# VectorE's fourth residual add placed directly behind its gate

## The edit

In VectorE's turn, residual 3 of tile `i - 5` stood after the shift of the head scores, seven operations behind its own gate (gate 1 and residual 1, the inverse and the context of the causal attention, statistics and variance of norm 2, the shift). It now stands directly behind its gate. The order of everything else, the waits and the buffers stay.

```diff
@@ turn(i, have) of VectorE
                 if have(5):
                     t = i - 5
                     gate(t, 3)
+                    residual(t, 3)
                 if have(2):
                     t = i - 2
                     gate(t, 1)
@@
                 if have(3):
                     t = i - 3
                     heads_shift(t)
-                if have(5):
-                    t = i - 5
-                    residual(t, 3)
                 if have(2):
                     t = i - 2
                     centre(t, 2)
```

## The program it belongs to

```python
# block 0 (T = 32, D = 144, H = 16 heads of 9)
mod = silu(c) @ Wa + ba                      # six vectors of D for each sequence
sh_msa, sc_msa, g_msa, sh_mlp, sc_mlp, g_mlp = split(mod, 6, axis=1)
x = x + g_msa[:, None, :] * attn(modulate(ln(x), sh_msa, sc_msa))      # causal, over t      residual 0
x = x + g_mlp[:, None, :] * (silu(modulate(ln(x), sh_mlp, sc_mlp) @ W1 + b1) @ W2 + b2)     # residual 1
# block 1
ada = silu(c) @ ada_w + ada_b
qkv = modulate(layernorm(x), ...) @ qkv_w + qkv_b
attn = softmax(einsum('nthd,ntkd->nthk', q * scale, k))                # 16 x 16 heads of one row
x = x + gate_msa[:, None, :] * (einsum('nthk,ntkd->nthd', attn, v) @ proj_w + proj_b)       # residual 2
x = x + gate_mlp[:, None, :] * (gelu(modulate(layernorm(x), ...) @ fc1_w + fc1_b) @ fc2_w + fc2_b)  # residual 3
```

## Baseline

| | |
|---|---|
| three runs | 217.34, 217.42, 218.3 us; median 217.42 |
| profiled execution: its own time, span | 217.01 us, 215.2 us |
| PE (TensorE matmul) busy | 167.2 us, 78% |
| DVE (VectorE) busy | 150.7 us, 70% |
| POOL (GpSimd) busy | 107.5 us, 50% |
| ACT (ScalarE) busy | 86.7 us, 40% |
| chain that ended last, shares | PE 44%, DVE 26%, POOL 17%, issue 7%, ACT 3% |
| POOL's idle time before its add for norm 3, at 96.94, 117.68, 138.36, 157.18 and 175.27 us | 1.12, 1.11, 1.05, 1.03 and 1.80 us |
| granted TensorE clock, 72 to 171 us; 171 to 187 us; 187 to 215 us | 1.00; 0.79; 0.76 |

### Profiler output for the unedited kernel

The page is one execution under the profiler, slowest core; times in us unless marked ns, Lnnn a source line. Parts: engine busy times, 40 slices in busy tenths (PEclk is TensorE's granted clock), DMA queues, the critical chain, the costliest instruction groups (busy, mean ns, idle before and its releaser), DMA issues.

```text
span 215.2 us, 5485 instructions
## 1 busy us (share of the span) xinstructions
PE 167.2 (78%) x2176; PEld 126.7 (59%) x2176; DVE 150.7 (70%) x398; ACT 86.7 (40%) x195; POOL 107.5 (50%) x183
## 2 busy tenths in 40 slices
PE   7598679699697898969796978796779577438383
PEld 2355458559446766956694668566557445427272
DVE  7612361478699898869977997799699859675401
ACT  2265513524524625841773197237125304421001
POOL 5110110146497299249905990796479369581100
PEclk9799857979969999999999999999999958957859
DMA  6932559999800000000000000000000000000000
GB/s 170 246 137 63 146 189 233 282 235 230 172 2 3 3 0 3 2 17 0 3 3 14 3 0 3 15 3 2 16 1 2 0 17 0 2 13 3 14 0 14
DMA packets 8477, 12.15 MB, mean 56 GB/s; under 512 B 1539, under 2 KB 7171, under 8 KB 8451
## 3 DMA queue, kind: packets, MB, share of 16 engines
q1 hardware_dynamic: 8196, 11.73, 21.4%
q10 hardware_dynamic: 254, 0.07, 0.1%
HBM read 10.98 MB, written 0.81 MB: 55 GB/s over the span
## 4 chain that ended last, share of the span: by engine, by line
PE 44%; DVE 26%; POOL 17%; issue 7%; ACT 3%; POOLq 0%; ACTq 0%; DVEq 0%
POOL pa L244 8%; PE bank_a L922 7%; PE bank_f L1029 5%; PE bank_e L1007 5%; POOL rstd L360 5%; DVE pq L236 3%; PE bank_f L994 3%; DVE X L623 3%; PE bank_f L1007 3%; PE bank_s L906 3%; PE bank_b L994 3%; DVE bank_d L696 3%; PE bank_e L1016 3%; DVE st L588 2%; POOL ve L358 2%
## 5 line engine op out<-in xcount | busy, mean ns | idle before, releaser
L358 POOL TENSOR_TENSOR ve<-mv,epst 128x1 f32<-128x1 f32 x32 | 7.6, 239 | 89.1 <-DVE mv L592 88.9
L236 POOL TENSOR_TENSOR pq<-QKV 128x288 f32<-128x288 f32 x48 | 39.0, 845 | 1.2 <-ACT QKV L486 1.2
L244 POOL TENSOR_TENSOR pa<-P,QKV 128x288 f32<-128x288 f32 x48 | 38.3, 820 | 2.6 <-ACT P L490 2.6
L696 DVE TENSOR_REDUCE bank_d<-pa 128x36 f32<-128x576 f32 x32 | 23.5, 741 | 2.2 <-POOL pa L244 2.0
L670 DVE TENSOR_REDUCE s<-pq 128x64 f32<-128x576 f32 x32 | 23.4, 730 | 1.1 <-POOL pq L236 1.0
L360 POOL TENSOR_TENSOR rstd<-ve,mhalf 128x1 f32<-128x1 f32 x32 | 20.5, 640 | 2.5
L1029 PE MATMUL bank_f<-wp,y 32*32 32x144 f32 (+1 forms) x320 | 12.2, 296 | 10.9 <-DVE X L623 10.9
L617 DVE TENSOR_TENSOR bank_f<-bank_f,MOD 128x144 f32<-128x144 f32 x16 | 5.0, 314 | 20.9 <-PE bank_f L1007 10.7
L994 PE MATMUL bank_f<-xmT,w1m 128*128 128x128 f32 x64 | 15.1, 324 | 3.1 <-ACT QKV L486 1.8
L1029 PEld LDWEIGHTS bank_f<-wp,y 32*32 32x32 f32 (+1 forms) x320 | 9.5, 109 | 12.2 <-DVE X L623 12.0
L601 DVE SCALAR_TENSOR_TENSOR bank_d<-X,mv,MOD 128x144 f32<-128x144 f32 x32 | 11.8, 376 | 6.3 <-ACT MOD L425 5.7
(11 more groups left out here) (130 smaller groups left out, 402.5 us busy)
## 6 DMA issues: line engine op xcount, KB each, us to landing
MOD<-kept SPq DMA_DIRECT2D x16, 216.0 KB, 5.9
MOD<-kept SPq DMA_DIRECT2D x16, 108.0 KB, 3.4
MOD<-kept SPq DMA_DIRECT2D x24, 54.0 KB, 3.5
wa<-in_wa SPq DMA_DIRECT2D x4, 270.0 KB, 5.4
w<-in_dn SPq DMA_DIRECT2D x2, 360.0 KB, 6.7
w1m<-in_up SPq DMA_DIRECT2D x2, 288.0 KB, 6.0
out<-X SPq DMA_DIRECT2D x8, 72.0 KB, 1.6
X<-in_x SPq DMA_DIRECT2D x1, 432.0 KB, 6.7
```

The source lines that it names most:

```text
L236: return engine.tensor_tensor(pq[:, hs], q.unsqueeze(2).broadcast_to([P, n, H, HD]), k.unsqueeze(1).broadcast_to([P, n, H, HD]), ALU.mult)
L244: return engine.tensor_tensor(pa[:, hs], p.unsqueeze(2).broadcast_to([P, n, HD, H]), v.unsqueeze(1).broadcast_to([P, n, HD, H]), ALU.mult)
L358: nc.gpsimd.tensor_tensor(ve[i][:], mv[i][:, 1:2], epst[:], ALU.add).then_inc(S[f"pool_ve{i}"], 1)
L696: nc.vector.tensor_reduce(o1[:, hs], pa[:, hs], axis=AX.X, op=ALU.add).then_inc(S["dve_o1"], 1)
```

## A guess before measuring

The prediction took a chain through residual 3, project1, VectorE and GpSimd as the bound, GpSimd's idle time limiting the gain: 4.3 + 1.4 + 0.2 = 5.9 us, so 217.4 - 5.9 = 211.5 us, range 209.4 to 213.8 us.

## Timing with the edit

New time over old: 0.9557, so faster.

The changed kernel took 0.9557 of the time of the kernel before (95% interval 0.952 to 0.9595). On 217.42 us that is 207.8 us, 9.6 us less; the range forecast ended at 209.4 us. The ratio compares the shorter executions of each kernel, 208.0 to 208.1 us against 217.3 to 218.3 us; over all executions side by side the medians were 210.7 against 217.86 us, 7.2 us less. The profiled execution took 213.83 us, with TensorE's clock low at its end; everything up to 165 us may be read from it, and a later trace serves for the tail.

A forecast was written before the change was run, and what follows sets the result against it.

The forecast's parts named there:

- Main cause: TensorE's project1, held by residual 3, would start at about 133.9 instead of 135.40, 1.5 us earlier; 5.9 us in all.
- GpSimd as the bound of each turn: GpSimd's idle time ahead of norm 3's add is all a full turn can win: 1.12, 1.11, 1.05, 1.03, together 4.3 us.
- The residual costs nothing where VectorE idles: Residual 3 (0.30 us) fits into VectorE's 1.35 us idle behind gate 3 and delays nothing.
- first turn of the tail: Turn at 175 us: 1.80 us idle less 0.3 us for residual 3 ahead of gate 1, about 1.4 us gained.
- a better granted clock in the tail could add some: In the tail, where the granted clock was 0.79, a better one could add to the gain; no size given.
- The strongest counter-case: If gate 1 and the causal context, not project1, carried the chain: 0.34 us added in each of seven turns, 219.8 us.

## Afterwards

### Why the direction was right and the size too small

**Main cause: shown.** The kernel is faster because the last residual add of a tile, now directly behind its gate on VectorE, releases the next tile's second attention projection (`project1`) on TensorE some 1.5 us earlier in each full turn. The forecast named this cause and priced it at 5.9 us in all. With the new order of VectorE kept, but the projection held back to its old point by two extra waits, the four full turns (cut on TensorE from MLP 0's product of tile 2 to that of tile 7) took 97.61 us, against 97.18 before and 92.43 to 92.58 in every trace that had the move in them. The release is the gain; VectorE's emptier stretch is none. Holding the projection back also brought back GpSimd's idle time ahead of the fourth norm's add, 1.12 to 1.21 us a turn; the matmuls that stand behind the projection in TensorE's list were held with it and are not separated from it.

**GpSimd as the bound of each turn: right.** The forecast took not the projection's 1.5 us but GpSimd's idle 1.03 to 1.12 us ahead of the fourth norm's add, 4.3 us for four turns. That idle time vanished and the stretch became 4.66 us shorter, 1.1 to 1.2 us per turn; in two further runs of the changed kernel it was 4.60 and 4.64 us. Of the 0.35 us above the forecast, 0.23 us are GpSimd's operation behind that add (`rstd`, 2.68 us over the four turns before, 2.45 us after), shorter in each turn.

**The residual costs nothing where VectorE idles: right.** It fits into a hole of 1.35 us, of which 1.01 us were left. In the first turn of the tail, where VectorE has no hole, a cost of 0.3 us was forecast: with both tails at full clock GpSimd's add for the third norm came 0.26 us later in the turn.

**The first turn of the tail, forecast at 1.4 us and 0.2 us more up to the next projection: mis-sized, as it stood on a row at low clock.** Unfilled, the stretch from MLP 0's product of tile 7 to the projection of tile 6 shrank by 2.4 us (19.08 to 16.68). With matmuls put into TensorE's idle time in both kernels, so that both ran at a clock of 1.00, it shrank by 1.09 us (17.87 to 16.78): GpSimd's next score products stood 0.89 us earlier in the turn, and the next residual, no longer behind the score shift, gave the other 0.20. The 1.80 us of idle time read from the trace held some low clock: in that turn the projection took 2.22 us in place of 1.43, and at full clock GpSimd idled 1.03 us there, as in a full turn. The other 1.3 us go with the clock. Before, it was 0.78 from this turn's projection on; with the move made for tiles 0 to 3 alone it was 0.67, and there TensorE's slow matmuls of MLP 1 carried the chain and the stretch took 19.17 us. In four traces with the move made for this turn the clock was 0.88 to 1.00, and at 0.88 the stretch was still 16.67 us. So the move and the higher clock came together in this turn; why the clock stood higher stays open.

**The step that failed: "a better granted clock in the tail could add some", left without a price, with a range of 2 us around the sum.** The low clock cost the kernel before 5.06 us of its tail in its trace (46.95 us, 41.89 when filled). The changed kernel lost from 3.7 to 8.0 us in its traces (44.48, 48.69 and 48.73 us, 40.77 filled). The rows of before showed a tail at 0.79 and 0.76; the runs show that this is a term of several us, and that it can go either way from one execution to the next. The range left it out.

**Where the 9.6 us are.** At one clock the three stretches gave 5.76 us, against 5.9 forecast. That they agree so well is in part luck: the full turns gave 0.35 us more and the tail's turn 0.5 us less than their terms. Of the 9.6 us measured, the traces of 215.2 and 207.4 us show 4.64 in the full turns, 2.41 in the turn behind them, 0.69 in a start-up that varies from 69.1 to 72.1 us over all traces, and 0.06 at the end. The other 1.8 us can't be read from a trace, as the changed kernel's executions of 206.2 to 206.3 us of span left none. They seem to go with the clock of the executions compared, which is not shown by a trace: the kernel before also took 215.6 us, at a mean clock of 0.920 in place of 0.905 in its trace, and the changed kernel's shortest execution, 207.9 us at 0.925, is 7.6 us below that. Over all executions the medians lay 7.2 us apart (210.7 and 217.86 us), and 5.8 us in a second comparison (214.15 and 219.9 us).

The Trainium skill, "TensorE: Matmul & The Clock Gate", section "What's actually happening", tells of a clock with two states, 1.2 and 2.4 GHz, set by how busy TensorE has lately been, and of a monitor that runs free of the kernel's start, so that one program meets it at different points. The traces agree as to the two levels and the difference between executions: the same matmuls of one program took 1.43 us at 1.00 (2.4 GHz) in one execution and 2.62 us at 0.50 (1.2 GHz) in another. Filling TensorE's idle time brought the tail to 1.00 up to 200 us. That the monitor runs free of the kernel's start is not shown by any run here.

**The strongest counter-case, 219.8 us if the gate and the causal attention's context behind the moved residual carried the chain, didn't come.** No trace shows a full turn longer for it.

### What to carry to other kernels

Where an engine reads a buffer that the next tile's matmuls will overwrite, place the last reader directly behind its own input, above all where its engine idles there: here an add of 0.3 us, parked behind seven others, held TensorE for 1.5 us a turn. Price the release at the smallest slack along the way to the engine that bounds the turn (GpSimd's 1.1 us), not at the wait that vanishes. Where the tail's granted clock is below 1.00, don't take durations or idle times from it at face value: put down what the matmuls would take at either level, and widen the range by the difference. Where the executions of one kernel differ by several us, as here, compare stretches of the traces cut at the same instructions before you trust the difference of two times.

### What the runs showed of the hardware

- With the granted clock one and the same program moved by 4.2 us between two executions (tail 44.48 and 48.69 us), while the busy times of VectorE, ScalarE and GpSimd in its last stretch stayed within 0.01 us.
- Matmuls that compute nothing of use, 52 of 128x512 in the idle stretches of a thin tail, made the kernel before faster: 211.7 us against 218.32 us for the kernel without them beside it (ratio 0.9717, 0.9587 to 0.9847). The changed kernel with 51 took 206.88 us. They kept the clock at 1.00 up to 200 us.
- Filling a single idle stretch of 3.5 us did not: from 180 to 200 us the clock was 0.76, against 0.70 in an unfilled execution.
- GpSimd's small operation `rstd` took 0.70, 0.70, 0.64 and 0.64 us in the four full turns in which the engine had idled 1.0 to 1.1 us ahead of the add before it, and 0.65, 0.64, 0.61 and 0.55 us in the changed kernel, where it had not. That the idle time is the reason is not shown.
